# A graph kernel's gated layer in two loops: plain scatter into a table sorted by source block, then gathers and sorted sums

**Trace summary.** The page is one execution under the profiler, slowest core; times in us unless marked ns, Lnnn a source line. Parts: engine busy times, 40 slices in busy tenths (PEclk is TensorE's granted clock), DMA queues, the critical chain, the costliest instruction groups (busy, mean ns, idle before and its releaser), DMA issues. The chain is left out here.

```text
span 8222.4 us, 114577 instructions
## 1 busy us (share of the span) xinstructions
PE 4708.2 (57%) x25979; PEld 3557.7 (43%) x25979; DVE 4455.2 (54%) x12284; ACT 789.3 (10%) x1853; POOL 5061.7 (62%) x4834
## 2 busy tenths in 40 slices
PE   2588886233333333333324666665499999708966
PEld 1477775133333333333322555552255555406744
DVE  7422223544444444444436777774666666658967
ACT  0111111000000000000001000001111111101112
POOL 0377776577777777777775777770266666404631
PEclk9755555566656666666656888886655555558977
DMA  3122222355555555555544555550588888613420
GB/s 124 38 55 55 55 55 67 96 98 96 98 96 98 98 97 99 96 98 99 96 85 142 149 148 147 148 139 6 159 249 248 248 248 247 193 17 97 124 59 13
DMA packets 1031359, 941.63 MB, mean 115 GB/s; under 512 B 398155, under 2 KB 845331, under 8 KB 1030219
## 3 DMA queue, kind: packets, MB, share of 16 engines
q0 software_dynamic: 266480, 437.26, 23.8%
q1 hardware_dynamic: 654851, 447.95, 20.7%
q10 hardware_dynamic: 109824, 54.54, 2.2%
HBM read 759.44 MB, written 179.79 MB: 114 GB/s over the span
## 5 line engine op out<-in xcount | busy, mean ns | idle before, releaser
L1125 POOL DMA_INDIRECT tab<-l_total,l_to_i x832 | 1326.7, 1595 | 345.2 <-issue 228.5
L1220 PE MATMUL l_pres<-l_xd,l_same 128*128 128x128 f32 x1664 | 402.8, 418 | 1800.7 <-DVE l_xs L1183 1800.7
L813 DVE TENSOR_SCALAR l_hot<-iota,rel 128x128 f32<-128x128 f32 x3328 | 792.3, 311 | 830.3 <-PE l_sums L962 804.4
L1220 PEld LDWEIGHTS l_pres<-l_xd,l_same 128*128 128x128 f32 x1664 | 344.6, 307 | 1843.6 <-DVE l_xs L1183 1843.6
L783 POOL DMA_INDIRECT l_ks<-kvm,l_idx x832 | 787.8, 947 | 440.5 <-issue 328.2
L783 POOL DMA_INDIRECT l_xs<-x,l_idx x832 | 827.5, 995 | 257.0 <-issue 221.3
L783 POOL DMA_INDIRECT l_kvs<-kv,l_idx x832 | 810.5, 974 | 281.8 <-issue 225.2
L783 POOL DMA_INDIRECT l_msg<-hs,l_idx x832 | 787.7, 947 | 270.9 <-issue 197.2
L1904 PE MATMUL l_q<-l_slab,l_pt 128*128 128x256 bf16 x2496 | 682.4, 412 | 0.0
L962 PE MATMUL l_sums<-l_hot,l_msg 128*128 128x128 f32 x1664 | 427.2, 438 | 190.7 <-DMA l_msg<-hs,l_idx 190.7
L1183 DVE TENSOR_TENSOR l_xs<-l_xs,l_ea 128x512 f32<-128x512 f32 x208 | 143.7, 691 | 694.1 <-DMA l_xs<-x,l_idx 694.1
(11 more groups left out here) (361 smaller groups left out, 8864.3 us busy)
## 6 DMA issues: line engine op xcount, KB each, us to landing
l_places<-rel_rows SPq DMA_DIRECT2D x624, 128.0 KB, 3.5
l_ea<-in_ea SPq DMA_DIRECT2D x208, 256.0 KB, 2.9
l_src_all<-in_src_row SPq DMA_DIRECT2D x208, 256.0 KB, 3.5
v_rows<-l_ks ACTq DMA_DIRECT2D x208, 256.0 KB, 5.3
l_v<-v_rows SPq DMA_DIRECT2D x208, 256.0 KB
l_slab<-q_parts SPq DMA_DIRECT2D x416, 96.0 KB
l_slab<-x_parts SPq DMA_DIRECT2D x208, 96.0 KB, 3.4
l_slab<-m_parts SPq DMA_DIRECT2D x208, 96.0 KB
```

Of the source, the lines that this page charges most:

```text
L813: made = eng.tensor_scalar(hot[:, slot(b), k, :], net.iota[:, :], place, None, ALU.is_equal)
L1125: eng.indirect_dma_start(out=tabs[k], out_offset=bass.IndirectOffsetOnAxis(ap=to_i[:, slot(b), k:k + 1], axis=0), in_=total[:, slot(b), k, ...
L1220: mm = eng.matmul(pres[b % 2][:, k, :], same[:, s, k, :], xd[:, s, k, :], start=True, stop=True)
```

**Starting point.**

| | before |
|---|---|
| median of the runs | 8216.67 us |
| time of the profiled execution / its span | 8224.09 us / 8222.4 us |
| TensorE, VectorE, ScalarE, GpSimd busy | 57%, 54%, 10%, 62% |
| the gated loop's adding scatters, first and last start | 1561.4 to 4284.6 us |
| granted TensorE clock in that loop, share of full | 0.61 |

**Task.**

```python
def _L1_gnn_ref(r, e, a):          # r: nodes x 128, e: edges x 128
    rij = r[a[:, 0]] * e           # a[:, 0] is the source
    rji = r[a[:, 1]] * e           # a[:, 1] is the destination
    out = segment_sum(rij, a[:, 1], num_segments=r.shape[0])
    out = out + segment_sum(rji, a[:, 0], num_segments=r.shape[0])
    return out
# then: x = layernorm(x + out)
```

**Modification.** The single gated loop is replaced by two. The first goes over the edges in destination order, hands out destination rows, multiplies, and writes each product row, with the source's place in its block of 128 nodes beside it (132 numbers), by a plain indirect DMA to its place in a new table that is sorted by source block; edges that don't belong to the visit go to a dump row. The second loop gathers source rows and sums over destinations as before, and in the same pass reads the sorted table in order, 10 units of 512 rows for each 8 visits, and sums its rows with a one-hot matrix. There are 49 source blocks. The places are worked out in a new setup stage (edge counts per block) and in the first layer's edge loop (a running count over 832 columns, two blocks in each turn); in that loop ScalarE also issues stores of blank rows to the last unit of each block. The four tables, their zeroing and their reading in the node stage are gone.

```diff
 AHEAD = 4
+SW = 10
+SR = SW // 2
+NB = (N + P) // P
+SU = NU + NB + 1
+ST = 512
+ROW = D + 4
+BC = 2 * VMAX // TV
 
 ALU = mybir.AluOpType
...
     net.expand = net.sb("expand", [2 * H, P])
-    net.src_f = net.sb("src_f", [P, NU * K4])
+    net.sorted_rows = net.table("sorted_rows", ((SU + 1) * UNIT, ROW))
     net.type_f = net.sb("type_f", [P, NU * K4])
     net.rel = net.sb("rel", [P, VMAX, K4])
...
+    net.place0 = order.sb("place0", [P, BC])
+    net.blocks = order.sb("blocks", [P, BC])
+    net.sorted_unit = order.sb("sorted_unit", [1, ST], I32)
+    net.sorted_base = order.sb("sorted_base", [1, ST], I32)
+    net.block_end = order.sb("block_end", [1, BC], I32)
+    net.dump, net.past_dump = order.sb("dump", [P, K4]), order.sb("past_dump", [P, K4])
     setup_edges(net)
     setup_visits(net)
-    setup_degrees(net, x_row, tabs)
+    setup_order(net)
+    setup_degrees(net, x_row)
 
 
 def rows_of(table, lo, n=GC):
...
-                steps.done(eng.tensor_copy(net.src_f[:, :], src_i[:, :]))
+                steps.done(eng.tensor_scalar(src_hi[:, :], src_i[:, :], 7, None, ALU.logical_shift_right))
+                steps.done(eng.tensor_scalar(src_lo[:, :], src_i[:, :], P - 1, None, ALU.bitwise_and))
+                steps.done(eng.memset(net.place[:, :], 0.0))
+                steps.settle()
+                steps.done(eng.tensor_copy(net.src_block[:, :], src_hi[:, :]))
+                steps.done(eng.tensor_copy(net.src_low[:, :], src_lo[:, :]))
...
 
-def setup_degrees(net, x_row, tabs):
+def setup_order(net):
...
+        same = n.sb("same", [P, NU * K4])
...
+            @block.vector
+            def _(eng):
+                steps = Steps(eng, dve)
+                steps.done(eng.memset(counts[:, :], 0.0))
+                steps.settle()
+                for c in range(NB):
+                    steps.done(eng.tensor_scalar(same[:, :], net.src_block[:, :], float(c), None, ALU.is_equal))
+                    steps.settle()
+                    steps.done(eng.tensor_reduce(counts[:, c:c + 1], same[:, :], AX, ALU.add))
+                    steps.settle()
+                assert steps.n == 1 + 2 * NB
...
+                steps.done(eng.scalar_tensor_tensor(out=net.place0[:, :], in0=units[:, :], scalar=float(UNIT), in1=before[:, :],
+                                                    op0=ALU.mult, op1=ALU.add))
+                steps.done(eng.tensor_reduce(base[:, :], ge[:, :, :], AX, ALU.add))
...
+                eng.tensor_copy(net.sorted_unit[:, :], tabs[:, 0, :])
+                eng.tensor_copy(net.sorted_base[:, :], tabs[:, 1, :])
...
+                eng.wait_ge(dve, 1 + 2 * NB)
+                eng.matmul(before[:, :], net.upper[:, :], counts[:, :], start=True, stop=True)
+                eng.matmul(total[:, :], net.ones[:, :], counts[:, :], start=True, stop=True).then_inc(spread, 1)
...
+                for t, of in enumerate((unit, base)):
+                    for c in range(C):
+                        mm = eng.transpose(tabs[:, t, c * P:(c + 1) * P], of[:, c:c + 1], net.ident[:, :])
+                mm.then_inc(tabs_in, 1)
...
-        zero, zeros, brought = n.sb("zero", [P, P], BF16), n.sb("zeros", [P, NT, D]), n.sem("brought")
+        zero, brought = n.sb("zero", [P, P], BF16), n.sem("brought")
         with nc.Block() as block:
             @block.sync
             def _(eng):
                 eng.dma_start(dst_i[:, :], dram["dst_tiles"]).then_inc(loaded, 16)
                 eng.dma_start(x_row[:, :, :], dram["x"].rearrange("(t p) d -> p t d", p=P)).then_inc(brought, 16)
-                eng.wait_ge(zeroed, 2)
-                for t in tabs:
-                    eng.dma_start(t[0:NP, :].rearrange("(p t) d -> p t d", p=P), zeros[:, :, :]).then_inc(brought, 16)
-                    eng.dma_start(t[NP:TR, :], zeros[:, 0, :]).then_inc(brought, 16)
-                eng.wait_ge(brought, 16 + 32 * len(tabs))
+                eng.wait_ge(brought, 16)
...
+def edges_gated_out(net, x1_parts):
+    nc, dram = net.nc, net.dram
+    n = net.scope("l1_")
+    with n:
+        ea = n.sb("ea", [P, R, K4, D])
+        places = n.sb("places", [P, R, UNIT], BF16)
+        pt = n.sb("pt", [P, R, UNIT], BF16)
+        slab = n.sb("slab", [P, R, 3, D], BF16)
+        rows = n.sb("rows", [P, R, K4, ROW])
+        inside = n.sb("inside", [P, K4])
+        to_i = n.sb("to_i", [P, R, K4], I32)
+        q = [n.ps(f"q{b}", [P, K4, D]) for b in range(R)]
+        ea_in, places_in, slab_in, pt_in, q_in, gated, to_in = (
+            n.sems(s, R) for s in ("ea_in", "places_in", "slab_in", "pt_in", "q_in", "gated", "to_in"))
+        put = n.gather_sems("put", R)
+        marks, dve = net.marks, n.sem("dve")
+        PER = 2
+        with nc.Block() as block:
+            @block.sync
+            def _(eng):
+                for i in turns(eng, turn_count(net, eng)):
+                    units, bases = look_up_units(net, eng, i), look_up_bases(net, eng, i)
+                    for b in range(TV):
+                        s = slot(b)
+                        load_places(net, eng, i, b, places, places_in, pt_in)
+                        eng.wait_ge(q_in[s], nth(i, b))
+                        mark(eng, marks)
+                        eng.dma_start(slab[:, s, :, :], x1_parts[bass.ds(bases[b], P), :].rearrange("p (c d) -> p c d", d=D)).then_inc(slab_in[s], 16)
+                        eng.wait_ge(gated[s], nth(i, b) * 2)
+                        mark(eng, marks)
+                        eng.dma_start(ea[:, s], dram["ea"][bass.ds(units[b] * UNIT, UNIT), :].rearrange(
+                            "(p k) d -> p k d", k=K4)).then_inc(ea_in[s], 16)
+            @block.gpsimd
+            def _(eng):
+                for i in turns(eng, turn_count(net, eng)):
+                    for b in range(TV):
+                        s = slot(b)
+                        eng.wait_ge(to_in[s], nth(i, b) + 1)
+                        eng.wait_ge(gated[s], nth(i, b) * 2 + 2)
+                        mark(eng, marks)
+                        for k in range(K4):
+                            eng.indirect_dma_start(out=net.sorted_rows, out_offset=bass.IndirectOffsetOnAxis(ap=to_i[:, s, k:k + 1], axis=0),
+                                                   in_=rows[:, s, k, :], in_offset=None).then_inc(put[s], 16)
+                n_turns = turn_count(net, eng)
+                for b in range(R):
+                    eng.wait_ge(put[b], n_turns * (TV // R * 64))
+                mark(eng, marks)
+            @block.vector
+            def _(eng):
+                eng.memset(rows[:, :, :, D:ROW], 0.0).then_inc(dve, 1)
+                for b in range(3):
+                    build_turned(net, eng, 0, b, places, places_in, pt, pt_in, q_in)
+                for i, final in rolling(eng, last_turn(net, eng)):
+                    units = look_up_units(net, eng, i)
+                    for b in range(TV):
+                        s = slot(b)
+                        u4 = bass.ds(units[b] * K4, K4)
+                        rel = net.rel[:, bass.ds(i * TV + b, 1), :].rearrange("p v k -> p (v k)")
+                        done = (i * TV + b) * PER + 1
+                        before, done_before = past(i, b, 1)
+                        eng.wait_ge(put[s], nth(i, b) * 64)
+                        eng.wait_ge(to_in[before], done_before)
+                        eng.wait_ge(dve, done)
+                        mark(eng, marks)
+                        eng.scalar_tensor_tensor(out=inside[:, :], in0=rel, scalar=float(1 - P), in1=rel, op0=ALU.add, op1=ALU.mult).then_inc(dve, 1)
+                        eng.tensor_copy(rows[:, s, :, D:D + 1], net.src_low[:, u4].unsqueeze(2)).then_inc(gated[s], 1)
+                        eng.wait_ge(dve, done + 1)
+                        mark(eng, marks)
+                        eng.scalar_tensor_tensor(out=inside[:, :], in0=inside[:, :], scalar=0.0, in1=net.place[:, u4],
+                                                 op0=ALU.is_le, op1=ALU.mult).then_inc(dve, 1)
+                        for visit in later(i, b, 3, final):
+                            build_turned(net, eng, *visit, places, places_in, pt, pt_in, q_in)
+                        eng.wait_ge(dve, done + 2)
+                        mark(eng, marks)
+                        eng.tensor_tensor(to_i[:, s, :], inside[:, :], net.dump[:, :], ALU.add).then_inc(to_in[s], 1)
+                        eng.wait_ge(q_in[s], nth(i, b) + 1)
+                        eng.wait_ge(ea_in[s], nth(i, b) * 16 + 16)
+                        eng.tensor_tensor(rows[:, s, :, 0:D], q[s][:, :, :], ea[:, s], ALU.mult).then_inc(gated[s], 1)
+                    mark(eng, marks)
+            @block.tensor
+            def _(eng):
+                for i in turns(eng, turn_count(net, eng)):
+                    for b in range(TV):
+                        s = slot(b)
+                        eng.wait_ge(pt_in[s], nth(i, b) + 1)
+                        eng.wait_ge(slab_in[s], nth(i, b) * 16 + 16)
```

(229 more changed lines are left out.)

275 lines of the change are left out of this document (79 added, 196 removed).

**After the run.** The edit saved 4.5% of the run time.

| | before | after |
|---|---|---|
| median | 8214.56 us (4 runs) | 7846.22 us (4 runs, 7838.71 to 7851.98) |
| ratio | | 0.955, 95% interval 0.9534 to 0.9567 |
| span of the profiled execution | 8222.4 us | 7850.3 us |
| GpSimd / VectorE / TensorE busy | 5061.7 / 4455.2 / 4708.2 us | 4515.2 / 4507.8 / 4720.6 us |

What follows compares the result with a forecast made beforehand. GpSimd was taken to bound the kernel where the change acts; -485 (gated loops) + 100 (edge counts) + 35 (blank stores) - 12 (node stage) = -362 us, about 7,855; predicted 7,860 us, range 7,770 to 8,170 us.

Steps and rivals of the forecast that it cites:

- The assumption on which it hung: First gated loop: a scatter without addition costs what a gather does, giving 5.3 us per visit, 1,100 us.
- the other case: First gated loop: plain scatter costs 1,595 ns, 8.0 us per visit, 1,670 us; kernel near 8,425 us; slower had chance 0.16.
- The two new loops: Gated layer's edges: first loop 1,100 us, second about 5.5 us per visit, 1,140 us; with 15 us of refilling 2,255 us.
- The saving: Gated layer's edges: two loops of 2,255 us replace one of about 2,740 us, 485 us saved.
- The edge counts per source block: New setup stage: 49 rounds of compare and reduction over 832 columns, 86 us, and 14 us behind them, added.
- The node stage: Gated layer's nodes: without four table loads and four GpSimd additions, 12 us given back.
- The ranks hide: First layer's edge loop: 52 times 3.6 us of VectorE work for the places adds nothing to the time.
- The fifty blank stores: ScalarE's 270 KB stores, before its first-loop work: 13.5 MB, 90 us at 148 GB/s, mostly overlapped, 35 us added.

**Why the prediction was right.**

The time, the range and the direction held: 7,860 us were forecast, 7,846 measured. One step failed, that the work for the places would hide behind GpSimd, and other terms made up for it.

**The main cause** is the price of one GpSimd call. An indirect DMA that adds at its target held GpSimd 1,595 ns in the old loop, a plain one holds it 971 ns in the new one, and GpSimd's calls, with the pauses between them, fill the old loop and the new first one. With only the addition taken out of the old single loop the kernel took 7,794.7 us, 424 less. With the addition put back into the new first loop (and the sorted table zeroed for it) it took 8,312.1 us, 94 more than the kernel before. So the plain scatter gives more than the whole gain; two loops and a sorted table are what makes a plain scatter possible, and they cost some of it back.

**The assumption on which it hung, that a plain scatter costs what a gather does,** was right: 971 against 970 ns in the mean, 969 against 944 in the median. The forecast took it from gathers alone, whose price didn't depend on row length; no scatter without addition stood in the profile before, so this step was a guess that held. It had the other case, a scatter at the adding one's price, at 8,425 us; the run that made that case real came to 8,312, mainly since a scatter and its pause took 1.86 us there and not the 2.0 of the old loop.

**The two new loops** were forecast at 2,255 us, 5.3 and 5.5 us per visit, and took 2,253 us, 5.1 and 5.5. The second loop is the slower one for the reason given, waits on TensorE: GpSimd stood 77.5 of 800 us waiting for TensorE's sums there, 0.5 us per visit. The saving was still 35 us larger (520 for 485), since the old loop was put at 208 x 13.2 = 2,740 us and had 2,773 with its start and end. The first loop's length doesn't depend on where its rows land: with places in plain order it took 1,059.8 us, with scattered ones 1,059.9.

**The waits of the old loop on its tables** were a small part. With the plain call it still took 11.1 us per visit, where two loops take 10.6; the two loops are 2,253 us against 2,340 of the single loop with plain calls. Of the 520 us saved, 433 are the call's and 87 the split's if the addition goes first; if the split goes first, it gives 34 us (2,739 us for two loops with the adding scatter) and the plain call 486. Either way the call has most of it.

**The edge counts per source block,** the new setup stage, were forecast at 100 us and cost 94 (49 x (1,020 + 594) ns = 79, the rest small steps and settling).

**The node stage** gives back 31 us instead of 12. The forecast counted four table loads and four GpSimd additions per group. Without them VectorE's first sum comes 1.8 us after the stage's start instead of 11.4, and the twelve groups after it take 55 us instead of 76. The second part was missing: VectorE waited for GpSimd only for the first group, but its own instructions were slower beside GpSimd's additions of 1.27 us. Its 52 normalizing steps took 674 ns each before and 342 after; 14 of the 52 took 1.28 to 1.36 us, each beside a whole GpSimd addition, and the 8 behind the last addition 0.34 to 0.35. That the additions did it is read from the two traces; no run took them out alone.

**"The ranks hide" was the step that failed.** The ranks are 52 steps of compare, running count and predicated copy on VectorE, about 3.6 us each, in the first layer's edge loop. The forecast put them at nothing beside GpSimd's calls, without saying why they should hide. VectorE was indeed idle enough, 22% busy in that loop before (64.5 of 300 us). They cost 56 of the loop's added 80 us: without them the kernel took 7,784.6 us. VectorE's time isn't the reason, since with compare and predicated copy kept and only the running count left out it took 7,789.5 us. The running count delays GpSimd directly: for each of 51 counts exactly one gather call begins while it is under way, and it ends 0.76 us after the count, 0.87 us late on average. Two additions of 1.02 us in the count's place cost nothing (7,792.9 us). Calls began there only in an addition's last 0.05 us, and the one that began earlier in it was 0.63 us late; that this timing saved them is the reading of the traces, no run shifted them. The low busy share of an engine doesn't tell whether its work holds another one.

The Trainium skill, in "SBUF — State Buffer", section "SBUF: two separate sides", says that VectorE and GpSimd share one pair of SBUF ports as an exclusive lock: whichever instruction starts first has it for its whole length. VectorE takes part in a two-port mode or, against a GpSimd instruction that reads SBUF, with two SBUF inputs. The trace agrees for calls that begin inside the running count, which has two SBUF inputs: 51 of 51 wait for its end. It doesn't agree for the other order: additions with two SBUF inputs that begin 0.17 to 0.19 us into a call take 1.02 to 1.03 us like all, and the call its usual 0.95 us, so the call doesn't keep the ports for its whole length. The compare, which reads one tile, holds calls as well (0.11 us in the mean); whether it runs in a two-port mode no run shows. Nor does any run show that it is this port and not another thing the two engines share.

**The fifty blank stores** at the head of that loop were put at 35 us and cost 24 us in the loop and 31 in all: with the stores moved to the degree counting, the kernel took 7,815.6 us. ScalarE was still issuing them 39.5 us into the loop, and GpSimd stood waiting for TensorE's sums 22.5 of the loop's first 100 us, with the stores moved 2.7. Whether ScalarE's queue or the full DMA engines held the work up stays open.

The errors had opposite signs: the gated loops and the node stage gave 35 and 19 us more than forecast, the first layer's loop cost 80 - 35 = 45 us more, and small terms of -6 and +6 us cancel. That the total came within 14 us is partly luck.

**What to carry to other kernels.**

Where one engine's calls fill a loop, look up the price of each kind of call before anything else: here leaving out the addition was worth 0.5 to 0.6 us of 1.6 on each of 832 calls, and it paid for a sort, 50 extra stores and a second pass over the edges. Before putting work on an idle VectorE beside a loop of indirect DMAs, ask how long its single instructions are; one that is longer than the distance between two calls has a call begin inside it for certain, and here that call waited for its end. Work taken off GpSimd can in the same way speed up VectorE's own instructions, as in the node stage. Put stores that nobody waits for into a stage with idle DMA engines, not at the head of a loop that needs the engine that issues them.

**What the runs showed of the hardware.**

- An indirect DMA of 128 rows holds GpSimd 0.94 to 0.97 us when nothing disturbs it, plain scatter or gather, 512-, 528- or 1,536-byte rows, and 1.55 us with an addition at the target; between two calls lie 0.30 us.
- Scattered target rows and rows in order (four apart in one call) made no difference (1,059.9 and 1,059.8 us for 832 scatters) in a loop that GpSimd's calls pace, at 150 GB/s and a DMA share of 0.54 and 0.52.
- A gather call that began inside a running count of 1.95 us on VectorE ended 0.76 us after the count, 51 of 51 times, 1.80 us long in the median instead of 0.95. A compare that ended 0.15 to 0.38 us into the call (one tile read) cost it 0.03 to 0.26 us.
- An addition of two SBUF tiles that began 0.17 to 0.19 us into a call cost neither the call (0.951 to 0.958 us) nor itself (1.02 us) anything; the one call that began 0.28 us into an addition was 0.63 us late.
- In the other direction, VectorE's normalizing step of 128 x 128 elements took 0.34 us alone and 1.28 to 1.36 us beside a whole GpSimd addition of 1.27 us.
- 832 x 0.584 us = 486 us, the difference in call length, is the whole difference of the first gated loop; the idle time before its scatters was the same with the addition and without (267.5 and 268.0 us).
